# Integer tiles turned by DMA transposes in place of TensorE transposes through PSUM

## The edit

All seven transposes of a group go to SyncE's DMA queue, in a fixed order within each step; the TensorE transposes, the PSUM banks they used and ScalarE's copies out go. The consumers wait on the DMA's semaphores, and `zqT` changes its layout. The first query loads of the softmax stage wait for all of the query and key transposes.

```diff
-        zqT = sb("zqT", [P, KC, GR], BF16)
+        zqT = sb("zqT", [P, TPG, KC, P], BF16)
@@ SyncE
-            with sp.Fori(1, G) as g:
-                sp.wait_ge(ctx_turned, g)
-                sp.dma_start(ctx[:, :, :], ctx_rows[:, bass.ds(TPG * g, TPG), :]).then_inc(ctx_in, 16)
+            def turned(dst, src, done):
+                sp.dma_start_transpose(dst, src.bitcast(U16)).then_inc(done, 16)
+            for l in range(G + 2):
+                a, b = l - 1, l - 2
+                if l + 1 < G:
+                    sp.wait_ge(ctx_turned, l + 1)
+                    sp.dma_start(ctx[:, :, :], ctx_rows[:, TPG * (l + 1):TPG * (l + 2), :]).then_inc(ctx_in, 16)
+                if 0 <= a < G:
+                    sp.wait_ge(zq_made, a + 1)
+                    if a:
+                        sp.wait_ge(h_mm, TPG * a)
+                    turned(zqT[:, :, :, :].rearrange("p i c q -> p (i c) q").bitcast(U16),
+                           zq[:, :, :].rearrange("p i d -> p (i d)"), z_turned)
+                if 0 <= b:
+                    sp.wait_ge(qn_made, b + 1)
+                    for i in range(TPG):
+                        turned(qT[:, :, TPG * b + i, :].bitcast(U16), qn[:, i].rearrange("p h q -> p (h q)"),
+                               q_turned[i])
+                if l < G:
+                    sp.wait_ge(k3_made, l + 1)
+                    for i in range(TPG):
+                        c = GR * l + P * i
+                        turned(keep["kT"][:, :, c:c + P].bitcast(U16), k3[:, i].rearrange("p h q -> p (h q)"),
+                               k3_turned[i])
+                if 0 <= a < G:
+                    for i in range(TPG):
+                        sp.wait_ge(hq_made, TPG * a + i + 1)
+                        if a:
+                            sp.wait_ge(w2_mm, TPG * (a - 1) + i + 1)
+                        turned(hqT[:, i, :, :].bitcast(U16), hq[:, i, :], h_turned[i])
             sp.wait_ge(made, MADE + PADDED + 1)
-            sp.wait_ge(q_evac, TPG)
+            for i in range(TPG):
+                sp.wait_ge(q_turned[i], 16 * G)
+                sp.wait_ge(k3_turned[i], 16 * G)
             sp.wait_ge(q_step, 4)
             for t in range(2):
                 load_queries(sp, keep, qT, t, t)
@@ TensorE: the transposes of zq, qn, k3 and hq go, and
                 if a.live:
-                    due(pe, z_evac, a.n + 1)
+                    due(pe, z_turned, 16 * a.n + 16)
...
                     hidden(a, 0)
...
                 if a.live:
-                    hidden_turned(a, 1)
...
+                    due(pe, x1_made, a.n + 1)
                     for i in range(TPG):
-                        due(pe, h_evac, TPG * a.n + i + 1)
+                        due(pe, h_turned[i], 16 * a.n + 16)
                         for c in range(FC):
                             last = pe.matmul(bank(OUT)[:, D * i:D * i + D], hqT[:, i, c, :], keep["w2T"][:, c, :],
                                              start=(c == 0), stop=(c == FC - 1))
@@ ScalarE: the copies of zqT, qT, kT and hqT go
-                    act.copy(both_chunks(zqT).bitcast(U32), bank(HIDDEN).bitcast(U32)[:, 0:KC * GR // 2]
-                             ).then_inc(z_evac, 1)
...
-                    hidden_turned(a, 0)
-                    hidden_turned(a, 1)
@@ VectorE and GpSimd: a tile is written anew only when its DMA transpose has ended
-                due(dve, h_turned, TPG * a.n)
+                due(dve, h_turned[i], 16 * a.n)
...
-                    due(dve, z_turned, a.n)
+                    due(dve, z_turned, 16 * a.n)
...
-                    due(pool, k3_turned, TPG * l.n)
+                    for i in range(TPG):
+                        due(pool, k3_turned[i], 16 * l.n)
```

More of the change, by code:

```diff
@@ L365, in front @@
         ks_step, kdiv, kint, kq_made = map(sem, ("ks_step", "kdiv", "kint", "kq_made"))
-        k3_step, k3_made, k3_turned, k3_evac = map(sem, ("k3_step", "k3_made", "k3_turned", "k3_evac"))
+        k3_step, k3_made = map(sem, ("k3_step", "k3_made"))
+        k3_turned = [sem(f"k3_turned{i}") for i in range(TPG)]
         f_stat, f_aggr, gain_step, gain_made, z_made, zg_made = map(
             sem, ("f_stat", "f_aggr", "gain_step", "gain_made", "z_made", "zg_made"))
-        zs_step, zr_made, zq_made, z_turned, z_evac = map(
-            sem, ("zs_step", "zr_made", "zq_made", "z_turned", "z_evac"))
+        zs_step, zr_made, zq_made, z_turned = map(sem, ("zs_step", "zr_made", "zq_made", "z_turned"))
         h_mm, gelu, hs_step, hr_made, hq_made = map(sem, ("h_mm", "gelu", "hs_step", "hr_made", "hq_made"))
-        h_turned, h_evac, w2_mm, x2_made = map(sem, ("h_turned", "h_evac", "w2_mm", "x2_made"))
+        h_turned = [sem(f"h_turned{i}") for i in range(TPG)]
+        w2_mm, x2_made = map(sem, ("w2_mm", "x2_made"))
         q_stat, q_aggr, q_var, q_rstd, r_made, r_turned, r_evac, xbp_made = map(
             sem, ("q_stat", "q_aggr", "q_var", "q_rstd", "r_made", "r_turned", "r_evac", "xbp_made"))
-        q1_mm, q1_evac, q_step, qdiv, qn_made, q_turned, q_evac = map(
-            sem, ("q1_mm", "q1_evac", "q_step", "qdiv", "qn_made", "q_turned", "q_evac"))
+        q1_mm, q1_evac, q_step, qdiv, qn_made = map(sem, ("q1_mm", "q1_evac", "q_step", "qdiv", "qn_made"))
+        q_turned = [sem(f"q_turned{i}") for i in range(TPG)]
         sums, total, mean, scale_made = sem("sums"), sem("total"), sem("mean"), sem("scale_made")
@@ L495, in context_turned @@
                 due(pe, ctx_in, 16 * n + 16)
-                due(pe, k3_evac, TPG * n - 1)
+                due(pe, q0_evac, KC * n)
                 turn32(bank(TURN), ctx, ctx_turned)
@@ L543, in hidden @@
                     for c in range(KC):
-                        last = pe.matmul(bank(HIDDEN + n), zqT[:, c, i * P:i * P + P],
+                        last = pe.matmul(bank(HIDDEN + n), zqT[:, i, c, :],
                                          keep["w1T"][:, c, 512 * n:512 * n + 512], start=(c == 0), stop=(c == KC - 1))
                 last.then_inc(h_mm, 1)
[L548 to L561, removed]
             def values_turned():
                 pe.wait_ge(vq_made, KC)
-                pe.wait_ge(q_evac, TPG * G - TPG)
+                pe.wait_ge(on_evac_a, 2 * TPG * G)
+                pe.wait_ge(on_evac_d, 2 * TPG * G)
                 for n in range(KB // NB):
@@ L584, in step @@
                     due(pe, o_made, a.n + 1)
-                    due(pe, k3_evac, TPG * a.n + TPG)
                     if l.live:
@@ L604, in step @@
                     due(pe, r_made, TPG * b.n + TPG)
-                    due(pe, h_evac, TPG * b.n + 1)
+                    due(pe, gelu, TPG * b.n + TPG)
                     turn32(bank(HIDDEN), z, r_turned)
@@ L619, in step @@
                     due(pe, r_evac, b.n + 1)
-                    due(pe, h_evac, TPG * b.n + 2)
                     row_product(bank(HIDDEN + 1), rT, keep["w1q"], q1_mm)
@@ L631, in step @@
                     key_features(l, 1)
[L632 to L642, removed]
                 if l.live:
@@ L654, in step @@
                 if a.live:
-                    due(pe, z_evac, a.n + 1)
+                    due(pe, z_turned, 16 * a.n + 16)
+                    if first(a):
+                        pe.wait_ge(w_evac, 4)
                     due(pe, q1_evac, b.n + 1)
@@ L665, in step @@
                     attend(l, 0)
[L666 to L684, removed]
                 if l.live:
                     attend(l, 1)
-                if a.live:
-                    due(pe, gelu, TPG * a.n + TPG)
-                    due(pe, q_evac, TPG * b.n + 1)
-                    hidden_turned(a, 0)
                 if follows(l):
@@ L696, in step @@
                 if a.live:
-                    due(pe, q_evac, TPG * b.n + 2)
-                    hidden_turned(a, 1)
-                    if l.live:
-                        due(pe, k3_evac, TPG * l.n + TPG)
+                    due(pe, x1_made, a.n + 1)
                     for i in range(TPG):
-                        due(pe, h_evac, TPG * a.n + i + 1)
+                        due(pe, h_turned[i], 16 * a.n + 16)
                         for c in range(FC):
@@ L756, in scaled @@
                                ).then_inc(hr_made, 1)
[L758 to L761, removed]
             def step(l, a, b):
@@ L794, in step @@
                         act.activation(kp[:, i, 0:512], bank((PAIR0, PAIR1)[i]), ACT.Relu).then_inc(kp_evac_a, 1)
-                if a.live:
-                    due(act, z_turned, a.n + 1)
-                    due(act, h_mm, TPG * a.n)
-                    act.copy(both_chunks(zqT).bitcast(U32), bank(HIDDEN).bitcast(U32)[:, 0:KC * GR // 2]
-                             ).then_inc(z_evac, 1)
                 if l.live:
@@ L818, in step @@
                     scaled(a, 0)
[L819 to L824, removed]
                 if a.live:
@@ L827, in step @@
                 if l.live:
[L828 to L833, removed]
```

(7 more changed lines are left out.)

## What the kernel has to compute

```python
x = x + linear_attention(layernorm(x), ctx, ctx)          # 16 heads, 64 features, a mask on the keys
# feed-forward with quantized rows: zq = round(z * 127 / max|z|), hq likewise
z = rms_norm(layernorm(x), gamma)
h = gelu(bit_linear(z, w1))                               # 256 -> 1024, weights -1, 0, 1
x = x + bit_linear(h, w2)                                 # 1024 -> 256
# softmax attention over 2,048 x 2,048 rows, 16 heads; q, k, v and the probabilities are quantized
q = fq_sym((layernorm(x) @ Wq + bq) * scale, axis=-1); k = fq_sym(ctx @ Wk + bk, axis=-1)
x = x + (fq_unsigned(softmax(q @ k.T)) @ fq_sym(v, axis=keys)) @ Wp + bp
x = x + experts(layernorm(x))
```

## The kernel as it stood

| what | value |
|---|---|
| time, median of 3 runs | 1060.74 us (1060.65 to 1065.43) |
| profiled execution: time, span | 1060.52 us, 1058.8 us |
| busy over the span: TensorE, VectorE, ScalarE, GpSimd | 797.1, 926.8, 719.7, 658.9 us |
| `front`, 142 to 171 us: TensorE, VectorE, ScalarE busy; granted clock | 27.30, 24.73, 12.89 us of 29; 1.00 |
| `front`, 320 to 340 us: the same | 11.80, 15.64, 10.20 us of 20; 0.75 |
| rounding of zq starts, two steps in a row | 133.12 and 170.16 us |
| the 16 DMA engines: busy share in `front`, and in the softmax stage | under 0.1 from 26 us on, and 0.5 to 0.7 |
| SyncE's issues of the first two query tiles' loads; landing of one | 339.37 to 343.48 us; 2.9 us |
| first load of the softmax stage on SyncE | 351.88 us |

### One profiled run, no edit

The page is one execution under the profiler, slowest core; times in us unless marked ns, Lnnn a source line. Parts: engine busy times, 40 slices in busy tenths (PEclk is TensorE's granted clock), DMA queues, the critical chain, the costliest instruction groups (busy, mean ns, idle before and its releaser), DMA issues.

```text
span 1058.8 us, 22349 instructions
## 1 busy us (share of the span) xinstructions
PE 797.1 (75%) x7447; PEld 511.7 (48%) x7541; DVE 926.8 (88%) x1734; ACT 719.7 (68%) x798; POOL 658.9 (62%) x653
## 2 busy tenths in 40 slices
PE   6999999999975666666667667666667766667798
PEld 5878878787754233333333333333333333334797
DVE  4788889889876899999999999999999999997343
ACT  2462453345234599988988988999898998997120
POOL 4324223222311198988988988898898898898200
PEclk9999999999987589888988988988887798896899
DMA  8000000000000676767656655665665665656600
GB/s 264 26 5 7 11 11 0 10 10 0 1 1 20 171 109 121 118 113 119 124 107 117 123 112 112 124 116 108 117 121 107 120 120 109 120 109 114 76 40 40
DMA packets 303176, 88.69 MB, mean 84 GB/s; under 512 B 290566, under 2 KB 301084, under 8 KB 303132
## 3 DMA queue, kind: packets, MB, share of 16 engines
q1 hardware_dynamic: 302928, 88.12, 42.2%
q10 hardware_dynamic: 204, 0.02, 0.0%
HBM read 12.34 MB, written 2.10 MB: 14 GB/s over the span
## 4 chain that ended last, share of the span: by engine, by line
DVE 30%; issue 28%; PE 6%; DVEq 1%; DMA 0%; POOL 0%; SPq 0%; POOLq 0%; ACT 0%
DVE s_score L1686 17%; DVE s_score L1694 11%; PE ps L1374 2%; PE ps L1333 1%; PE ps L1637 1%; PE ps L1384 1%; PE ps L1660 1%; PE ps L1358 0%; DVE qT L1460 0%; DVE qT L1474 0%; DVEq L1684 0%; DMA qT<-x_all 0%; DVE s_stats L1464 0%; POOL s_rstd L1517 0%; DVE s_rz L1701 0%
## 5 line engine op out<-in xcount | busy, mean ns | idle before, releaser
L1733 ACT ACTIVATE s_prob<-s_score,s_bias,sq_tile 128x2048 uint8<-128x2048 f32 x256 | 536.0, 2094 | 61.2 <-POOL s_bias L1751 58.7
L1760 POOL TENSOR_SCALAR s_pT<-v1T 128x2048 bf16<-128x2048 uint8 x256 | 486.0, 1899 | 22.6 <-PE ps L1660 1.4
L1637 PE MATMUL ps<-kT,v1T 128*128 128x512 bf16 x938 | 340.3, 443 | 205.2 <-DVE s_score L1694 190.6
L1694 DVE TENSOR_SCALAR_CACHE_REDUCE s_score<-ps,s_smax 128x1024 f32<-128x1024 f32 x256 | 327.8, 1280 | 1.1 <-PE ps L1637 1.1
L1686 DVE TENSOR_SCALAR_CACHE_REDUCE s_score<-ps 128x1024 f32<-128x1024 f32 x256 | 312.3, 1220 | 4.1 <-PE ps L1637 3.9
L1637 PEld LDWEIGHTS ps<-kT,v1T 128*128 128x128 bf16 x1024 | 63.1, 100 | 350.5 <-DVE s_score L1694 344.9
L1660 PEld LDWEIGHTS ps<-w,s_pT 128*128 128x128 bf16 x4096 | 148.7, 100 | 83.7 <-issue 36.4
L1660 PE MATMUL ps<-w,s_pT 128*128 128x16 bf16 x4096 | 145.6, 172 | 3.5 <-POOL s_pT L1760 3.5
L1751 POOL TENSOR_SCALAR s_bias<-s_smax,sq_tile 128x1 f32<-128x1 f32 x256 | 67.7, 265 | 57.0 <-DVE s_score L1694 35.1
L1176 POOL TENSOR_SCALAR f_var_q<-f_mv 128x2 f32<-128x2 f32 x8 | 1.8, 222 | 121.5 <-DVE f_mv L862 121.5
L1733 ACT ACTIVATION_READ_ACCUMULATOR s_prob<-s_score,s_bias,sq_tile 128x1 f32 x256 | 47.8, 187 | 0.0
(11 more groups left out here) (177 smaller groups left out, 1153.2 us busy)
## 6 DMA issues: line engine op xcount, KB each, us to landing
v1T<-qT SPq DMA_DIRECT2D x32, 128.0 KB, 2.9
v1T<-s_prob SPq DMA_TRANSPOSE x256, 3.0
ctx<-in_ctx SPq DMA_DIRECT2D x8, 256.0 KB, 2.7
qT<-in_L_ffn_w SPq DMA_DIRECT2D x2, 1024.0 KB, 7.0
gu<-in_L_ffn_gate_up_proj SPq DMA_DIRECT2D x4, 512.0 KB, 6.3
qT<-x_all SPq DMA_DIRECT2D x16, 128.0 KB, 5.6
out<-qT SPq DMA_DIRECT2D x4, 512.0 KB, 2.6
x_all<-in_x SPq DMA_DIRECT2D x1, 1792.0 KB, 12.1
```

What stands on the lines that cost most here:

```text
L1637: last = pe.matmul(bank((SA[at.k % 2], SB)[half] + n), q_tile[:, at.slot(), at.head() // 2, at.head() % 2, :], keep["kT"][:, at.head() // ...
L1694: dve.tensor_scalar(score[:, n, HALF:ROWS], both(SB), 1.0, smax[:, n, 0:1], ALU.mult, ALU.max, accum_out=smax[:, n, 1:2]).then_inc(max_b, 1)
L1733: act.activation(prob[:, at.k % NP, :], score[:, n, :], ACT.Exp, bias=bias[:, n:n + 1], scale=sq_tile[:, at.slot(), 0, at.head():at.head() ...
L1760: pool.tensor_scalar(pT[:, v.k % NV, :, :].rearrange("p (w j) q -> p w j q", j=2), words[:, v.k % NW, :].bitcast(U8).rearrange("p (w q j) ...
```

## A guess before measuring

Steps of about 37 us, TensorE and VectorE both nearly full, closed by the w2 product. Later hidden integers 14 us, last normed rows 2, end 5.5, clock 4: sum 25 us slower, predicted 1085 us, range 1067 to 1106.

## Timing with the edit

Change in run time: +3.3%.

The changed kernel took 1097.64 us, median of four runs (1094.35 to 1098.74), against 1061.6 us for the kernel before in the same comparison: a ratio of 1.0327, 95% interval 1.0292 to 1.0363, 36 us slower. The profiled execution has a span of 1095.1 us, 36.3 us more than before.

What follows compares the result with a forecast made beforehand.

Steps and rivals of the forecast that it cites:

- The product with w2 closes the step: Group loop, 26 to 320 us: TensorE's in-order product with w2 ends at 154.25 us; VectorE resumes at 154.35 with its result.
- The 4 us a step that the transposes took from TensorE do not come back: Group loop: 52 transposes a step leave TensorE, about 4 us, mostly just ahead of the w2 product, where it waits longer.
- The other way that the prediction weighed: TensorE sets the step: 3 of 4 us return in seven steps, less 7 us at the end; about 1047 us; faster 0.07.
- Queue and landing cost 2 us a step: Hidden integers queue on SyncE behind query and key transposes, then land; w2 product ends later: 2 us, seven steps, 14 us.
- The longer gap of TensorE lowers its clock at times, 4 us: TensorE's longer gap should lower its granted clock at times; 4 us added to the whole time.
- The last group's normed rows cost 2 us: Last group: no other work hides the landing of the normed rows' DMA transposes; adds 2 us.
- The end costs 5.5 us: First query loads wait for all transposes, so attention starts near 357.5 us instead of 351.88: 5.5 us.

## Afterwards

### Why the prediction was right, and which term was too small

The forecast was 1085 us, slower, with a range of 1067 to 1106; 1097.64 us were measured. The direction and the mechanism held; what the fallen clock costs was put at less than half of its size.

The main cause: turned by DMA, the hidden integers reach the product with w2 later (in the step that was read it starts 3.30 instead of 1.25 us behind the second integers), and behind TensorE's longer wait the product runs at half the clock (3.57 instead of 1.91 us). This product closes each step, and the steps went from 37.2 to 41.2 us. Of the 36 us lost, the way of the hidden integers makes 22: putting these alone back on TensorE brought the changed kernel from 1097.64 to 1075.32 us, and moving these alone to DMA brought the kernel before from 1061.19 to 1083.53 us. Half of the 22 us or somewhat more is the clock, as products showed that were added into TensorE's wait and that nobody reads (11 us came back); the rest, by difference, is the later start. The other five transposes of a group cost the remaining 14 us (1075.32 against 1061.6 us), 7 of them at the end of `front`.

- **The product with w2 closes the step.** Right. VectorE's wait for it grew from 1.44 to 5.77 us in the step that was read, and from 100 to 290 us no other wait of VectorE grew by as much as 1 us at a time.
- **The 4 us a step that the transposes took from TensorE do not come back.** Right. Its busy time between 60 and 280 us fell from 209.3 to 183.9 of 220 us, and the steps got longer all the same. The other way that the prediction weighed, 3 of these 4 us won in each step and about 1047 us in all, did not happen.
- **Queue and landing cost 2 us a step.** Right in size. With the clock held up by added products, hidden integers to sum took 5.17 instead of 3.26 us, 1.9 us more. In the traces the queue is the larger part of that: with the hidden integers issued ahead of queries and keys, the product started 2.01 us behind the second integers instead of 3.30, against 1.25 through TensorE and ScalarE, so some 1.3 us are the queue and 0.8 us the transposes' own issue and landing. The times do not confirm so large a queue: that order took 1094.06 us in the median of five executions, 3.6 us less than the changed kernel, with overlapping intervals of the ratio (1.0309 against 1.0327), and the trace is of the fastest of them, 1087.93 us. Why the others gained less stays open.
- **The longer gap of TensorE lowers its clock at times, 4 us.** Too small: this is the step that failed. The clock fell each time, not at times. The granted clock was 0.50 through the product in every one of the eight groups, and the product took 3.57 us each time (before 1.91 in five and 2.68 to 3.27 in three). In the step that was read the clock was still at 0.85 in the first part of the key product behind it (2.32 against 1.89 us). Filling the wait with seven unread products a step, which only adds work, took the time from 1097.64 to 1086.64 us: 11 us, not 4. It is rather more than 11, as the eighth product was not filled, and in the first step the added products ran on too long (the sum came at 84.66 instead of 82.76 us). The Trainium skill, "TensorE: Matmul & The Clock Gate", section "HAM oscillation — how this bites in real kernels", describes a loop in which a wait for a DMA brings the clock down for the work behind it, each time round. The trace agrees: eight products, all at 3.57 us.
- **The last group's normed rows cost 2 us.** Measured 1.6 us: from the integers' end to the first product 2.88 us (343.97 to 346.85) instead of 1.32. In the other steps TensorE did not wait for them.
- **The end costs 5.5 us.** Measured 6.65 us: the first softmax load came 9.49 instead of 2.84 us behind the last queries, 4.4 us of it the query loads that had moved behind all transposes.

The two terms that were too small, by 7 us for the clock and about 1 us for the end, make 8 of the 12.6 us between forecast and median. The parts (11 us clock, 11 us later start by difference, 1.6 and 6.65 us) add up to some 30 of the 36 us. Two more are seen that the forecast did not have: with the hidden integers back on TensorE the steps were still 0.5 us longer than before (37.68 against 37.17 us), with the product at 2.3 to 2.9 us, and the softmax stage of the changed kernel was 1.6 us longer from its first load on. No run was made for these, and what causes them stays open.

### What to carry to other kernels

Taking work from a busy engine pays only if what then ends last is not later: price the whole way from the last producer to the next consumer, and count it once a step (here, from the second hidden integers to the product, 1.25 us through TensorE and ScalarE, and 3.30 us through the DMA, or 2.01 with no query or key transposes ahead in the queue). If the new way leaves TensorE idle for several us (here 4.3 to 7.9), price the work behind the wait at half its clock in every step, as all eight products here had it. A DMA transpose fits where other work covers its landing: the normed rows' 2.4 us cost TensorE no wait in the seven steps where other products ran meanwhile, and one wait in the last; the Trainium skill, "DMA: Bandwidth & Descriptors", section "Rules for kernel authors", puts it as issuing early and waiting late, and the trace agrees in those steps.

### What the runs showed of the hardware

- Added, unread TensorE work, seven products a step in the wait for the hidden integers, made the changed kernel 11 us faster: the product behind it kept the full clock (1.00 granted, 2.14 us, against 0.50 and 3.57 us).
- Short waits were enough for the lower clock in one arrangement and not in another: with the hidden integers alone on DMA, waits of 1.82 and 1.35 us stood ahead of a product of 3.59 us at a granted clock of 0.50; before, waits of 0.97, 0.24 and 0.49 us stood ahead of one of 1.91 us at 1.00.
- In the 7 us of TensorE's wait in the changed kernel, with six DMA transposes of 128 x 1024 bf16 issued in a row, the 16 DMA engines were 0.98 busy at 184 GB/s. The issues of these transposes took 1.27 to 1.33 us in the median, against 1.23 us in the softmax stage, and they landed in 3.2 to 3.4 us instead of 3.0.
